# A recurrent stack: first step without products on the zero state, first chunk's projections in fp32, transfers reordered, end rewritten

### What is the reference?

```
def gru(video, seq, ...):                    # layer 0, h starts at zero
    vz, vr, vh = video @ C_z + b_z, video @ C_r + b_r, video @ C + b
    step: z  = sigmoid(x_t @ W_z + h @ U_z + vz)
          r  = sigmoid(x_t @ W_r + h @ U_r + vr)
          hh = tanh(x_t @ W + r * h @ U + vh)
          h  = (1 - z) * h + z * hh
# layer 1: MoE with a shared SiLU expert and the top 2 of 8 GELU experts,
#          logits x @ router_w.T + t_emb @ router_t_w.T
# layer 2: adapter; layer norm of the condition, GELU(c @ W1), @ W2 gives per-sequence
#          low-rank factors a1, b1, a2, b2; mid = gelu(x @ down + (x a2) b2),
#          out = mid @ up + (mid b1) a1
# layer 3: h = tanh(x_t @ Wx + h @ Wh + b), h starts at the condition vector
x = x + gru(...); x = x + moe(x); x = x + adapter(x); x = x + rnn(x)
```

### What was edited?

- GRU step 0 of chunk 0 makes no product on the zero state: its candidate and its z gate come straight from `ps_b`, where the condition terms are, with the 32 columns of step 0 added by two fp32 products; biases go in at the tanh. The new state is `(tanh + 1) * cand` alone.
- The projections of the other 7 steps of chunk 0 are fp32 products of `gru` and `xin` (224 columns), where there were nine products of split parts. The split of W in `gate_hi` and `gate_lo` is done later, in steps 0 and 1, for chunk 1.
- Transfers: W goes out alone on ScalarE's queue as its second, U third on SyncE's queue, the constants, x of chunk 1, the router's terms, the adapter's weights, a quarter of W2, the MoE's weights, and the other three quarters follow. The condition is loaded once rather than four times in the first transfer.
- The scaling of U for the gates moves from GpSimd to VectorE. The layer norm's last part, its transpose, the router's terms, the adapter's first layer and its products move to later slots; the fillers per slot are other numbers.
- At the end the recurrent steps of chunks 13 and 14 stand between other products, on TensorE and ScalarE, and parts of the gates' chain, MoE and adapter are in another order.

```diff
-            sp.dma_start(gru[:, G_W:G_END], gru_pack[:, G_W:G_END]).then_inc(s_gru, 16)
+            sp.dma_start(gru[:, G_U:G_COND4], gru_pack[:, G_U:G_COND4]).then_inc(s_gru_u, 16)
+            sp.dma_start(const[:, :], const_pack).then_inc(s_const, 16)
             sp.dma_start(xin[1][:, :], x_t[:, CB:2 * CB]).then_inc(x_loaded[1], 16)
+            sp.dma_start(gru[:, G_COND4:G_END], gru_pack[:, G_COND4:G_END]).then_inc(s_router_t, 16)
+            sp.dma_start(ada[:, :], ada_pack).then_inc(s_ada, 16)
+
+            def load_adapter_part(q):
+                m = ADAPTER_PARTS[q]
+                sp.dma_start(w2[:, m], w2_pack[:, m]).then_inc(s_w2[q], 16)
+
+            load_adapter_part(0)
             sp.dma_start(rnn[1][:, cols(ST - 1)], gru_pack[:, 0:B]).then_inc(s_h30, 16)
-            sp.dma_start(ada[:, :], ada_pack).then_inc(s_ada, 16)
-            for q, m in enumerate(ADAPTER_PARTS):
-                sp.dma_start(w2[:, m], w2_pack[:, m]).then_inc(s_w2[q], 16)
             sp.dma_start(moe[:, :], moe_pack).then_inc(s_moe, 16)
+            for q in range(1, 4):
+                load_adapter_part(q)
...
-            def low_x_first():
-
-                pool.wait_ge(x_hi_ready, 1)
-                pool.tensor_tensor(x_lo[:, :], xin[0][:, :], x_hi[:, :].bitcast(f32),
-                                   ALU.subtract).then_inc(x_lo_ready, 1)
-
             pool.memset(filler[:, :], 0.0).then_inc(s_fill, 1)
-            pool.memset(hist[1][:, cols(ST - 1)], 0.0).then_inc(h_zero, 1)
             pool.memset(lnstat[:, 5:6], -0.5).then_inc(s_half, 1)
             pool.memset(gates_by_token[:, 2 * NE:32], 0.0).then_inc(turn_pad_ready, 1)
 
+            pool.wait_ge(s_cond_w, 16)
+            pool.tensor_scalar(half_bz[:, :], gru[:, G_B + 2:G_B + 3], 0.5, None, ALU.mult).then_inc(half_bias, 1)
             pool.wait_ge(ln_dve, LN_VAR)
             pool.wait_ge(s_half, 1)
             pool.tensor_tensor(lnstat[:, 4:5], lnstat[:, 3:4], lnstat[:, 5:6], ALU.pow).then_inc(ln_pow, 1)
 
-            low_x_first()
-            pool.wait_ge(s_gru, 16)
-            pool.tensor_scalar(u_scaled[:, 0:2 * D], gru[:, G_U:G_U + 2 * D], 0.5, None, ALU.mult).then_inc(u_ready, 1)
-            pool.tensor_scalar(u_scaled[:, 2 * D:3 * D], gru[:, G_U + 2 * D:G_END], 0.25, None,
-                               ALU.mult).then_inc(u_ready, 1)
+            pool.wait_ge(s_gru_u, 16)
+            pool.tensor_scalar(u_scaled[:, 2 * D:3 * D], gru[:, G_U + 2 * D:G_COND4], 0.25, None,
+                               ALU.mult).then_inc(u_cand_ready, 1)
...
             for n in range(3):
                 last = mm(ps_b[:, n * B:(n + 1) * B], gru[:, G_C + n * 128:G_C + (n + 1) * 128],
                           gru[:, G_COND:G_COND + B], start=(n == 0), stop=True, skip_group_check=True)
-                if n < 2:
-                    keep_warm(1)
             last.then_inc(v_mm, 1)
-            keep_warm(1)
-
-            pe.wait_ge(ln_dve, LN_OUT)
-            pe.wait_ge(s_const, 16)
-            nc.tensor.transpose(ps_c[:, 0:B], lnbuf[:, 2, :], ident[0:B, 0:B]).then_inc(ln_tp, 1)
-            keep_warm(2)
+            keep_warm(3)
...
-            pe.wait_ge(gate_lo_ready, 1)
-            project_r(-1, 1)
-            project_h(1)
-            project_z(-1, 1)
-            project_low_r(-1, 1)
-            project_low_h(1)
-            project_low_z(1)
+            def first_columns(out, n):
+
+                return mm(out, gru[:, G_W + n * D:G_W + (n + 1) * D], xin[0][:, 0:B], start=False, stop=True,
+                          skip_group_check=True)
+
+            def first_chunk(out, n):
+
+                mm(out[:, B:CB], gru[:, G_W + n * D:G_W + (n + 1) * D], xin[0][:, B:CB], start=False, stop=True,
+                   skip_group_check=True)
+
+            pe.wait_ge(v_ready, 1)
+            pe.wait_ge(x_loaded[0], 16)
+            pe.wait_ge(s_gru, 16)
+            first_columns(ps_b[:, B:2 * B], 2).then_inc(c_mm, 1)
+            first_columns(ps_b[:, 2 * B:3 * B], 1).then_inc(z_mm, 1)
+            pe.wait_ge(rh_first, 1)
+            first_chunk(ps_rh[0][:, 0:CB], 0)
+            first_chunk(ps_rh[0][:, CB:2 * CB], 2)
 
             def iteration(h, p):
                 c = 2 * h + p
                 for s in range(ST):
                     before = hist[p][:, cols(s - 1)] if s else hist[1 - p][:, cols(ST - 1)]
-                    if has(c, 0):
-                        if isinstance(c, int) and c * ST + s == 0:
-                            pe.wait_ge(h_zero, 1)
-                            pe.wait_ge(u_ready, 2)
-                        need(pe, h_ready, c * ST + s)
+                    moving = has(c, 0) and not first_step(c, s)
+                    if moving:
+                        if isinstance(c, int) and c * ST + s == 1:
+                            pe.wait_ge(u_gates_ready, 1)
+                        pe.wait_ge(h_ready, c * ST + s)
                         mm(ps_rh[p][:, cols(s)], gate_u(0), before, start=False, stop=True,
                            skip_group_check=True).then_inc(r_mm, 1)
+                        if isinstance(c, int) and c * ST + s == 1:
+                            pe.wait_ge(z_first, 1)
+                            first_chunk(ps_z[0][:, 0:CB], 1)
                         mm(ps_z[p][:, cols(s)], gate_u(1), before, start=False, stop=True,
                            skip_group_check=True).then_inc(z_mm, 1)
                     slot_a(h, p, c, s)
-                    if has(c, 0):
-                        pe.wait_ge(rh_ready, c * ST + s + 1)
+                    if moving:
+                        if isinstance(c, int) and c * ST + s == 1:
+                            pe.wait_ge(u_cand_ready, 1)
+                        pe.wait_ge(rh_ready, c * ST + s)
                         mm(ps_rh[p][:, CB + s * B:CB + (s + 1) * B], gate_u(2), rh[:, :], start=False, stop=True,
                            skip_group_check=True).then_inc(c_mm, 1)
                     slot_b(h, p, c, s)
...
+            pe.wait_ge(n_prefilled, LAST)
+            step(LAST - 2, 1)
             pe.wait_ge(logit_ready, c)
             up_high(ps_c, 0, 0)
-            pe.wait_ge(hid_ready, 2 * c - 2)
-            moe_down(2)
-            moe_down(3).then_inc(moe_mm, 1)
-            pe.wait_ge(n_prefilled, LAST)
-            step(LAST - 2, 1)
             up_high(ps_c, 1, 1)
             up_low(ps_c, 0, 0)
             up_low(ps_c, 1, 1).then_inc(sw1_mm, 1)
             step(LAST - 2, 2)
-            u_and_down(c, slice(0, CB))
-            step(LAST - 2, 3)
+            pe.wait_ge(hid_ready, 2 * c - 2)
+            moe_down(2)
+            moe_down(3).then_inc(moe_mm, 1)
             up_high(UP_BANKS[1], 0, 6)
             up_high(UP_BANKS[1], 1, 7)
-            add_low_rank(c, um_ready, 1, pre_mm)
+            step(LAST - 2, 3)
+            u_and_down(c, slice(0, CB))
             up_low(UP_BANKS[1], 0, 6)
             up_low(UP_BANKS[1], 1, 7).then_inc(rw1_mm, 1)
             step(LAST - 2, 4)
             pe.wait_ge(gelu_ready, 2 * c - 2)
             up_high(ps_b, 0, 2)
+            add_low_rank(c, um_ready, 1, pre_mm)
             up_high(ps_b, 1, 3)
-            v_and_up(c)
             up_low(ps_b, 0, 2)
             up_low(ps_b, 1, 3).then_inc(sw3_mm, 1)
             step(LAST - 2, 5)
+            v_and_up(c)
             pe.wait_ge(wide_ready, 1)
             gates_by_row()
+            step(LAST - 2, 6)
             add_low_rank(c, vm_ready, 0, ada_mm)
-            step(LAST - 2, 6)
+            step(LAST - 2, 7)
             pe.wait_ge(shared_ready, c)
             shared_down(0, LAST_MOE)
             shared_down(1, LAST_MOE)
...
             step(LAST - 1, 1)
-            step(LAST - 1, 2)
...
             whole_group(0, DOWN_BANKS, A_DOWN, x1)
-            step(LAST - 1, 3)
+            step(LAST - 1, 2)
             add_group(0, DOWN_BANKS, 1, um_group, pre_group)
             whole_group(1, DOWN_BANKS, A_DOWN, x1)
+            step(LAST - 1, 3)
             add_group(1, DOWN_BANKS, 1, um_group, pre_group)
             step(LAST - 1, 4)
-            step(LAST - 1, 5)
             low_rank_group(0, B1, mid, mid_group, v_mm_group)
             low_rank_group(1, B1, mid, mid_group, v_mm_group)
             whole_group(0, ADD_BANKS, A_UP, mid)
-            step(LAST - 1, 6)
+            step(LAST - 1, 5)
             add_group(0, ADD_BANKS, 0, vm_group, ada_group)
             whole_group(1, ADD_BANKS, A_UP, mid)
+            step(LAST - 1, 6)
             add_group(1, ADD_BANKS, 0, vm_group, ada_group)
             step(LAST - 1, 7)
...
-            act.dma_start(const[:, :], const_pack).then_inc(s_const, 16)
+            act.dma_start(gru[:, G_W:G_U], gru_pack[:, G_W:G_U]).then_inc(s_gru, 16)
...
+                    if first_step(c, s):
+
+                        act.wait_ge(c_mm, 1)
+                        act.wait_ge(z_mm, 1)
+                        act.wait_ge(half_bias, 1)
```

(135 more changed lines are left out.)

28 lines of the change are left out of this document (15 added, 13 removed).

### What does the profiler show before the change?

How to read it: one execution, slowest core, us unless ns; L and a number is a source line. 1 busy time by engine, 2 the same in 40 slices (tenths; PEclk the granted TensorE clock), 3 DMA queues, 4 the chain that set the end, 5 groups by cost and what they waited for, 6 DMA issues and landing times.

```text
span 315.0 us, 7599 instructions
## 1 busy us (share of the span) xinstructions
PE 308.4 (98%) x2369; PEld 286.3 (91%) x2369; DVE 216.3 (69%) x954; ACT 163.2 (52%) x680; POOL 25.8 (8%) x43
## 2 busy tenths in 40 slices
PE   8999999999999999999999999999999999999986
PEld 4788988999999999999999999999999999998973
DVE  4347777777777777777767777777777777777520
ACT  4434354465646465665556465655656564554322
POOL 4000000000010100001010101000010101000110
PEclk9999999999999999999999999999999999999999
DMA  7800020202011030303020120303030200102101
GB/s 229 334 2 19 4 83 2 85 3 84 3 49 57 4 100 3 101 0 102 0 75 27 29 73 2 100 2 100 0 101 1 72 30 27 60 5 83 53 19 33
DMA packets 17299, 17.00 MB, mean 54 GB/s; under 512 B 4064, under 2 KB 16256, under 8 KB 17280
## 3 DMA queue, kind: packets, MB, share of 16 engines
q1 hardware_dynamic: 17088, 16.64, 16.8%
q10 hardware_dynamic: 192, 0.12, 0.1%
HBM read 14.40 MB, written 2.36 MB: 53 GB/s over the span
## 4 chain that ended last, share of the span: by engine, by line
PE 93%; DMA 3%; DVE 2%; ACT 1%; issue 1%; SPq 0%; POOL 0%; DVEq 0%
PE ps_a L523 9%; PE ps_z L682 9%; PE ps_n L594 8%; PE ps_rh L680 7%; PE ps_rh L687 7%; PE ps_c L367 6%; PE ps_b L367 6%; PE ps_a L528 5%; PE ps_a L466 5%; PE ps_a L485 4%; PE ps_rh L367 3%; PE ps_b L374 3%; PE ps_n L598 2%; PE ps_n L334 2%; PE ps_c L374 2%; PE ps_a L460 2%
## 5 line engine op out<-in xcount | busy, mean ns | idle before, releaser
L912 ACT ACTIVATE rgate<-ps_rh 128x32 f32<-128x32 f32 x128 | 25.3, 198 | 65.5 <-PE ps_rh L680 65.4
L918 ACT ACTIVATE cand<-ps_rh 128x32 f32<-128x32 f32 x128 | 25.3, 198 | 49.4 <-PE ps_rh L687 48.9
L682 PE MATMUL ps_z<-hist,u_scaled 128*128 128x32 f32 x256 | 49.6, 276 | 0.0
L1220 DVE SCALAR_TENSOR_TENSOR rh<-rgate,hist 128x32 f32<-128x32 f32 x128 | 25.0, 195 | 33.8 <-ACT rgate L912 30.1
L594 PE MATMUL ps_n<-rnn,ada 128*128 128x32 f32 x256 | 47.5, 268 | 0.6 <-ACT rnn L905 0.6
L680 PEld LDWEIGHTS ps_rh<-hist,u_scaled 128*128 128x128 f32 x256 | 41.6, 190 | 6.9 <-DVE hist L1233 4.3
L594 PEld LDWEIGHTS ps_n<-rnn,ada 128*128 128x128 f32 x256 | 40.3, 191 | 4.4 <-ACT rnn L905 3.3
L1229 DVE SCALAR_TENSOR_TENSOR take<-zgate,cand 128x32 f32<-128x32 f32 x128 | 24.1, 189 | 28.8 <-ACT cand L918 28.7
L687 PE MATMUL ps_rh<-rh,u_scaled 128*128 128x32 f32 x256 | 42.3, 247 | 0.0
L680 PE MATMUL ps_rh<-hist,u_scaled 128*128 128x32 f32 x256 | 41.5, 244 | 0.2 <-DVE hist L1233 0.2
L687 PEld LDWEIGHTS ps_rh<-rh,u_scaled 128*128 128x128 f32 x256 | 38.3, 188 | 3.2 <-DVE rh L1220 3.0
(11 more groups left out here) (172 smaller groups left out, 657.5 us busy)
## 6 DMA issues: line engine op xcount, KB each, us to landing
gates_wide<-gate_rows_scratch SPq DMA_DIRECT2D x62, 128.0 KB, 3.0
xin<-x_t_dram SPq DMA_DIRECT2D x16, 128.0 KB, 2.4
w<-w_pack_dram SPq DMA_DIRECT2D x4, 512.0 KB, 7.3
out_dram<-yout SPq DMA_DIRECT2D x15, 128.0 KB, 2.5
moe<-moe_pack_dram SPq DMA_DIRECT2D x1, 908.0 KB, 10.0
gru<-gru_pack_dram SPq DMA_DIRECT2D x1, 384.0 KB, 4.4
ada<-ada_pack_dram SPq DMA_DIRECT2D x1, 337.5 KB, 4.4
gru<-gru_pack_dram SPq DMA_DIRECT2D x1, 262.0 KB, 3.0
```

Source lines behind the costliest of these rows:

```text
L682: mm(ps_z[p][:, cols(s)], gate_u(1), before, start=False, stop=True, skip_group_check=True).then_inc(z_mm, 1)
L912: fn(rgate[:, :], ps_rh[p][:, cols(s)], ACT.Tanh, scale=0.5).then_inc(r_ready, 1)
L918: fn(cand[:, :], ps_rh[p][:, CB + s * B:CB + (s + 1) * B], ACT.Tanh).then_inc(cand_ready, 1)
L1220: v.scalar_tensor_tensor(rh[:, :], rgate[:, :], 1.0, before, ALU.add, ALU.mult).then_inc(rh_ready, 1)
```

### How fast was the old version?

| | before |
|---|---|
| median of 3 runs | 321.57 us (317.4 to 321.79) |
| profiled execution, its own time | 317.01 us |
| its span in the trace | 315.0 us |
| TensorE matmul busy | 308.4 us, 98% |
| VectorE busy | 216.3 us, 69% |
| ScalarE busy | 163.2 us, 52% |
| GpSimd busy | 25.8 us, 8% |
| granted TensorE clock, mean | 1.000 |
| chain that ended last | TensorE 93%, DMA 3%, VectorE 2%, ScalarE 1% |

### Faster or slower?

Change in run time: -0.81%.

| | before | after |
|---|---|---|
| median of the runs timed together | 319.49 us (4 runs: 317.18, 317.4, 321.57, 321.79) | 314.25 us (4 runs: 313.98, 314.1, 314.4, 316.51) |
| ratio of the fast runs | | 0.9919, 95% interval 0.9896 to 0.9943 |
| profiled execution, its own time | 317.01 us | 314.1 us |
| its span | 315.0 us | 312.0 us |
| TensorE matmul busy | 308.4 us | 306.6 us |

The change makes the kernel 0.8% faster (2.6 us); the spans differ by 3.0 us.

What follows compares the result with a forecast made beforehand. The prediction took latency to bound the front and TensorE the back, with TensorE 98% busy in the middle. Front 3.1 plus end 1.2 gave 4.3 us: 313.1 from the lowest run, 317.3 from the median, 316.0 likeliest, range 311.5 to 318.5.

Steps and rivals of the forecast that it cites:

- Every microsecond won before the second step reaches the end: Middle: with TensorE 98% busy, time won before the second step, or in the last twenty microseconds, shifts the end by as much.
- nothing of its work per chunk changes: Middle of the kernel: TensorE's work per chunk stays the same, so early gains should pass through undiminished.
- W lands with U and the splits follow: Front, before: high parts split only at 6.09 us, low parts and twelve products follow, first step runs 8.53 to 10.49.
- the twelve of the forecast: Front, kernel before: twelve products were said to follow the split of the weights, ahead of the first step.
- The second step starts near 7.1 us: Front: with W earlier and fillers between condition products gone, the second step starts 3.4 us earlier.
- net gain of the front 3.1: Front: 3.4 us earlier second step, less 0.3 us given back in steps one to three.
- the 5.0 of the forecast: Front: condition terms ready near 5.0 us instead of 6.6, their products starting at 3.73 without fillers between them.
- forecast for 6.7: Front: first state near 6.7 us, after three fillers, two narrow products, two tanh and one VectorE operation, about 0.2 us each.
- The give-back: Steps one to three: a 224-column fp32 product, moved splits, transposes and the adapter's waits cost 0.3 us.
- The end brings 1.2 us: End: up-projection about 1.3 us sooner, last chunk's input product about 1.2; reordering ahead of that brings nothing.
- From the median it is 317.3, from the lowest 313.1, so 316.0: Whole kernel: 4.3 us off median 321.57 or lowest run 317.4; 316.0 taken as likeliest.
- The transfers could land too late and give all back: First chunk: reordered adapter and MoE weight transfers land late and stall it, 322.5 us; chance of slower 0.04.

### Why was the prediction right in its range and wrong in its sum?

The text here gives each step of the forecast in a few words and then what the traces and runs show.

**The main cause of what was measured.** Without the low-clock runs the kernel is 0.8% faster (ratio 0.9919, 0.9896 to 0.9943; spans 315.0 and 312.0 us). Most of that is the GRU's first step without products on its zero state: with an ordinary first step put back in the changed kernel (and seven fillers, so that the clock holds) it took 316.51 us and 2.0 us more span, which is level with the kernel before (0.9985, 0.9961 to 1.0009). Without these fillers, and before its clock fell, the third state came 2.04 us later than in the changed kernel (13.78 against 11.74), 1.92 of it behind the condition terms. What is left of the 2.64 us by which the change brings that state forward, 0.60, is the rest of the new start together. The short first step alone, in the kernel before, was not run. The rewritten end brings up to 0.7 us: alone it took 316.70 us against 317.42 in the runs at full clock.

**Every microsecond won before the second step reaches the end.** Nearly. States 3 to 53 stay 2.61 to 2.65 us earlier, so TensorE's busy middle passes a gain on. But from 2.61 us it falls to 2.28 over the five passes of the loop. The step that failed is "nothing of its work per chunk changes": the work did not, but on VectorE the hand-over from one operation to the next does, at one place of each pass, and delays a state there by about 0.1 us. In the first pass an idle gap of 0.26 us stands one operation earlier; in the four others the second operation starts 0.22 us after the first instead of 0.11. With the end alone rewritten the drift was 0.06 us the other way, and with the layer norm put first again 0.08 us. What makes the hand-over slower stays open.

**W lands with U and the splits follow: that is what held the first step.** This step was wrong. In the kernel before two chains ended together: the split of W (7.21 us), and the condition terms, held back until 6.34 by a layer norm on VectorE and spread over the banks by ScalarE until 7.23. (Behind them stood nine split products, not the twelve of the forecast.) With W sent together with U the changed kernel's third state was 0.34 us later, with split products 0.37 us, and in both 0.28 to 0.29 us of it was the condition products running slower in that run. Neither part is worth more than about 0.1 us alone. With the layer norm put ahead of the condition terms, these started 0.48 us later and the third state came 0.65 us later, 0.28 us of which that execution's slower condition products would have cost anyhow. The way from the condition terms to the third state took 14.38 - 6.34 = 8.04 us before and 11.74 - 5.21 = 6.53 us after; the terms themselves came 1.13 us earlier. Together that is 2.64 us. Of the 1.13 us, 0.81 needs the condition products, which lost the fillers between them, to end at 5.10 instead of 5.91, and only the rest, an estimate, could be had by moving the layer norm alone. With the end alone rewritten, in an execution with a quicker start, these products ended at 5.16 us and the terms still came at 6.30, so there it was nearly all the norm. The fillers between the products were not tested by themselves.

**The second step starts near 7.1 us; net gain of the front 3.1.** It started at 7.45, 3.04 us earlier and not 3.4. The condition terms were ready at 5.47 us, not at the 5.0 of the forecast, while the way from them to the first state took 1.46 us and not 1.7; so the first state, forecast for 6.7, was ready at 6.93, closer than its parts. And TensorE was in two fp32 products and two fillers until 7.45: the sum followed the chain of data and left out what stood in TensorE's own queue. The give-back was put at 0.3 us and was 0.4 by the third state, since in the second step the z projection (0.62 us), a filler and a transpose stand ahead of the candidate's product, which starts 0.66 us after `r*h` instead of 0.25. With the drift of 0.33 to 0.36 the front's net is 2.3 us at the end of the middle.

**The end brings 1.2 us.** The mechanism held: both idle times (0.29 and 0.45 us) are gone and the up-projection of the last adapter chunk is 3.47 us earlier, 1.1 more than the product at the stretch's start (2.39). But the steps were not removed, only moved: three now follow the up-projection's first product instead of two, and 2.82 - 2.35 = 0.47 us is given back. The reordered products ahead of it cost 0.24 us rather than nothing. What is left is 0.61 - 0.24 = 0.37 us. A wait of 0.40 us for the gates' transfer was gone in the profile after, which brings the stretch from the last GRU state to the end to 29.22 us from 29.93, 0.71 less; but such a wait came and went between executions (0.81 us in the one with split products for the first chunk), so whether the change removed it is not shown. The runs at full clock put the rewritten end at 0.7 us. The size of this term was 0.4 to 0.7, not 1.2.

**From the median it is 317.3, from the lowest 313.1, so 316.0.** The sum was 4.3 us and 3.0 were measured. The 316.0 stands for a kernel before of 320.3 us, which lies between its two kinds of runs, while its runs at full clock took about 317.3: 3.0 us too much there, the largest error, against 1.3 too much in the sum. That the time, 314.25 us, fell so well inside the range owes something to luck, as the two errors work against each other. The 321.6 us runs of the kernel before are not noise around one time. In 27 later runs of it, six had a mean granted clock of 0.982 to 0.984 and took 321.2 to 322.8 us, one had 0.891 and took 348.67; the other twenty took 316.7 to 319.2. Where such a run was profiled (on the same start with a new end), TensorE stood idle 0.95 us for the layer norm and 0.57 us for the split of W, and the clock fell to half, 1.2 GHz, from 7.7 to 17.9 us. The changed kernel has neither wait: its TensorE is busy for 5.00 of the 5 us after 5 us, against 3.49 in that run and 4.69 in the profile of before. In 16 runs of the changed kernel and of three variants with the same short first step no clock was under 0.998. Against eight low clocks in 38 runs with the old start that is little data but all one way: the change seems to take away a risk that the forecast did not see. That idle time is what lowers the clock is shown by a pair of kernels that differ in seven fillers (told in the last section); that it is so in each low run of the kernel before is argued from the one profile.

**The transfers could land too late and give all back.** They did not. In the profile after the change no engine waited for the adapter's or the MoE's weights in the first 20 us.

### What carries over to other kernels?

Where a recurrence starts from zeros, leave its first products out: that shortened the start by more than any change in how the data came in. When several inputs end together, as here the split, the layer norm and the prefill, find out which ones a new order moves before a gain is put down to one, and then read the engine's own queue as well as the chain of data. And look at the clock of every run before a median is trusted: with the old start, low clocks cost 4 to 5 us in 7 of 38 runs and 31 us in one, and a variant whose start was only a little emptier than with fillers lost 17 to 31 us in all four of its runs.

### What did the runs show that was not expected?

- The clock can stay low with TensorE fully busy. In the variant with an ordinary first step and few fillers TensorE was busy for 3.80 of the 5 us after 5 us, and the clock was at 0.50 from 15 to 80 us, with 20.00 of 20 us busy in the last 20 of them; the four runs took 333.75 to 347.19 us. With seven more fillers it was busy for 4.41 of the 5 us, and nine of ten runs kept 1.000. The Trainium skill, in "TensorE: Matmul & The Clock Gate", Part 1 on the clock gate, says that an idle TensorE goes back to 1.2 GHz and a busy one rises to 2.4. The fall behind idle time agrees with this pair, where the waits were short, none over 0.53 us. The rise did not come for 65 us of full work, and there the measurement decides.
- The speed of the first products differs from run to run. The six matmuls of the condition products took 1.05 us in the changed kernel, 1.33 in three variants and 0.75 in the filled one, whose condition terms came at 4.88 us instead of 5.21 or 5.50. The same part of the Trainium skill says that the point at which the clock rises varies between runs of one kernel; by that, a shift of 0.3 us at the start need not be a variant's doing. One pair of traces agrees that it differs by execution: the kernel before and the one with only its end rewritten have the same start, and their last two condition products began at 5.44 and at 4.86 us. The granted clock reads 1.00 in all of these starts, so that the clock is the reason is not shown. It is why single starts are better compared from the condition terms on.
- At one place in each of the five passes of the loop two operations of VectorE follow each other more slowly in the changed kernel (0.22 instead of 0.11 us, in the first pass an idle gap of 0.26 us), with the same code there. It was 0.11 us again when the layer norm was put back ahead of the condition terms, which changes code ahead of the loop only, and it is worth 0.06 to 0.09 us a pass. What fixes it was not tried.
